# POOL's residual behind the second norm's low part, and V of the cross-attention in another PSUM bank, in the middle layers of a four-layer transformer decoder

## The diff under test

V of the cross-attention (`proj2`) goes to MIX_BANK, and is read from there; V of the self-attention stays in EV_BANK. POOL's residual (x rows plus the output bias, 128x512) of round r gets one more wait: for norm 2's low part of round r-2, which DVE computes in section x1.

```diff
 class Project16:
-    def __init__(self, kit, name, w, stream):
+    def __init__(self, kit, name, w, stream, v_bank=None):
         sb = kit.sb
         self.w, self.stream = w, stream
+        self.v_bank = EV_BANK if v_bank is None else v_bank
...
     def pe_v(self, pe, r, banks, src):
-        banks.claim(pe, r, EV_BANK)
+        banks.claim(pe, r, self.v_bank)
         for b in range(B2):
-            ins = product(pe, banks.psum[:, EV_BANK, b * DM:(b + 1) * DM],
+            ins = product(pe, banks.psum[:, self.v_bank, b * DM:(b + 1) * DM],
...
         ins.then_inc(self.v_in_psum.sem, 1)
-        banks.read(EV_BANK, self.v_ready, 1, r=r)
+        banks.read(self.v_bank, self.v_ready, 1, r=r)
...
     def dve_v(self, dve, r, psum):
...
-                psum[:, EV_BANK, b * DM:(b + 1) * DM].rearrange("p (g e d) -> p g e d", e=2, d=DK),
+                psum[:, self.v_bank, b * DM:(b + 1) * DM].rearrange("p (g e d) -> p g e d", e=2, d=DK),
...
-    def pool_residual(self, pool, r, sum_ready):
+    def pool_residual(self, pool, r, sum_ready, *quiet):
+        for signal, n in quiet:
+            pool.wait_ge(signal.sem, signal.at(n, 1))
         pool.wait_ge(self.rows_loaded.sem, self.rows_loaded.at(r, 16))
         pool.wait_ge(sum_ready.sem, sum_ready.at(r, 0))
...
 def phase16_full(nc, tag, x, ctx_t, masks, packed, room, cols, rows):
-        proj1, proj2 = (Project16(kit, f"a{i + 1}", layer.weights_of(i), stream) for i in range(2))
+        proj1, proj2 = (Project16(kit, f"a{i + 1}", layer.weights_of(i), stream, (EV_BANK, MIX_BANK)[i])
+                        for i in range(2))
...
                 if ok(0):
-                    layer.pool_residual(pool, r, norm1.sum_ready)
+                    quiet = [(norm2.lo_ready, Back(r, 2))] if ok(-2) else []
+                    layer.pool_residual(pool, r, norm1.sum_ready, *quiet)
```

## What the kernel has to compute

```python
sa = _mha(x, x, x, tgt_mask, ...)
x = _ln(x + sa, ln1_g, ln1_b)
ca = _mha(x, enc_output, enc_output, memory_mask, ...)
x = _ln(x + ca, ln2_g, ln2_b)
ff = jax.nn.relu(x @ ff_w1 + ff_b1) @ ff_w2 + ff_b2      # 256 -> 1024 -> 256
x = _ln(x + ff, ln3_g, ln3_b)
```

## Where the time went without the edit

| | |
|---|---|
| median of 3 runs | 3434.45 us (3421.87 to 3435.01) |
| profiled execution | 3435.44 us, its span 3433.7 us |
| mean granted TensorE clock | 0.96 |
| PE / weight loads / DVE / ACT / POOL busy | 90% / 78% / 60% / 56% / 44% of the span |
| 1700 to 2900 us (middle layers): PE busy | 1144.30 of 1200 us, granted clock 1.00 |
| the same stretch: DVE / ACT / POOL busy | 972.10 / 875.44 / 649.41 us |

### Its profile

One profiled execution on the slowest core, in us unless ns is written; L12 is line 12 of the kernel. 1 busy time (PEld: TensorE's weight loads), 2 busy tenths in 40 slices (PEclk: granted clock), 3 DMA queues, 4 the chain that ended last, 5 costly groups with the idle time before them and its releaser, 6 DMA issues. The chain is left out here.

```text
span 3433.7 us, 82098 instructions
## 1 busy us (share of the span) xinstructions
PE 3076.1 (90%) x28400; PEld 2674.2 (78%) x28400; DVE 2075.7 (60%) x4306; ACT 1909.6 (56%) x7826; POOL 1493.9 (44%) x1874
## 2 busy tenths in 40 slices
PE   7999998699999999547999999999999999848886
PEld 5999998389999999536888888888888888745664
DVE  2445544244444444336877787888788878726665
ACT  2444444134444444226777777777777777616775
POOL 1223422113444444612455555555555555543444
PEclk8999999799999999768999999999999999979999
DMA  2222221311111110132222222233111111122221
GB/s 103 62 74 67 62 90 37 141 35 38 46 50 52 52 52 25 39 111 76 84 72 71 63 67 71 90 91 123 56 55 57 59 61 56 32 78 82 87 87 57
DMA packets 218094, 232.77 MB, mean 68 GB/s; under 512 B 41920, under 2 KB 183232, under 8 KB 215360
## 3 DMA queue, kind: packets, MB, share of 16 engines
q1 hardware_dynamic: 217920, 230.49, 21.2%
HBM read 148.57 MB, written 65.01 MB: 62 GB/s over the span
## 5 line engine op out<-in xcount | busy, mean ns | idle before, releaser
L1735 ACT ACTIVATE middle_stage<-middle_psum,middle_neg_max 128x128 f32<-128x128 f32 x2048 | 725.2, 389 | 350.0 <-DVE middle_neg_max L1715 349.8
L1735 ACT ACTIVATION_READ_ACCUMULATOR middle_stage<-middle_psum,middle_neg_max 128x1 f32 x2048 | 468.4, 229 | 0.0
L1715 DVE TENSOR_REDUCE middle_neg_max<-middle_psum 128x4 f32<-128x512 f32 x512 | 337.6, 681 | 66.1 <-PE middle_psum L1678 65.6
L1689 PE MATMUL middle_psum<-middle_eye,middle_stage 128*128 128x128 f32 x2048 | 322.5, 280 | 30.3 <-DVE middle_p_turned_odd L1721 20.7
L1689 PEld LDWEIGHTS middle_psum<-middle_eye,middle_stage 128*128 128x128 f32 x2048 | 230.6, 142 | 89.0 <-issue 46.5
L1644 POOL TENSOR_TENSOR middle_attended_lo<-middle_mix,middle_attended_hi 128x256 fp32r<-128x256 f32 x128 | 94.5, 738 | 327.7 <-DVE middle_attended_hi L1727 327.7
L97 PE MATMUL middle_psum<-middle_n_yt_hi,middle_w_lo 128*128 128x256 f32 x640 | 194.4, 304 | 42.6 <-DVE middle_n_yt_lo L1870 20.8
L536 POOL TENSOR_TENSOR cross_ff_hidden_lo<-cross_ff_relu,cross_ff_hidden_hi 128x256 fp32r<-128x256 f32 x128 | 100.8, 789 | 279.8 <-DVE cross_ff_hidden_hi L531 279.8
L1637 POOL COPY middle_inverse_row<-middle_inverse 128x128 f32<-128x128 f32 x256 | 68.0, 295 | 333.9 <-DVE middle_inverse L1604 299.7
L1945 POOL TENSOR_TENSOR middle_ff_hidden_lo<-middle_ff_relu,middle_ff_hidden_hi 128x256 fp32r<-128x256 f32 x256 | 186.7, 749 | 58.0 <-DVE middle_ff_hidden_hi L1939 58.0
L1721 DVE COPY middle_stage<-middle_psum 128x512 f32<-128x512 f32 x256 | 175.5, 685 | 19.6 <-PE middle_psum L1689 19.4
(11 more groups left out here) (346 smaller groups left out, 10895.5 us busy)
## 6 DMA issues: line engine op xcount, KB each, us to landing
middle_stage<-middle_a_k SPq DMA_DIRECT2D x1024, 16.0 KB, 1.8
middle_xt_hi<-x_hi SPq DMA_DIRECT2D x32, 256.0 KB, 2.8
middle_xt_lo<-x_lo SPq DMA_DIRECT2D x32, 256.0 KB, 3.0
middle_ct_hi<-context_hi SPq DMA_DIRECT2D x32, 256.0 KB, 2.9
middle_ct_lo<-context_lo SPq DMA_DIRECT2D x32, 256.0 KB, 3.1
middle_x_rows<-x_rows SPq DMA_DIRECT2D x32, 256.0 KB, 2.7
middle_mask_flags<-flags SPq DMA_DIRECT2D x128, 64.0 KB, 1.9
x_rows<-middle_n_z SPq DMA_DIRECT2D x32, 256.0 KB, 2.2
```

The costliest lines, as they stand in the source:

```text
L1689: ins = pe.transpose(banks.psum[:, TURN_BANK, x * SEQ:(x + 1) * SEQ], self.sh.p_wide[:, 4 * b + t, x, :], self.sh.eye[:])
L1715: dve.tensor_reduce(self.sh.neg_max[:, 4 * b + t, :], psum[:, SCORE_BANKS[t], :].rearrange("p (x k) -> p x k", x=4), AX_X, ALU.max, negate ...
L1735: ins = act.activation(self.sh.p_wide[:, 4 * b + t, x, :], psum[:, SCORE_BANKS[t], x * SEQ:(x + 1) * SEQ], ACT.Exp, bias=self.sh.neg_max[: ...
```

## Expected

TensorE was taken to set the pace in the middle layers. Bank and residual gains, 1.45 us a round in about 30 rounds, made 43 us, taken as 37 because some returns: 3397 us, range 3380 to 3420.

## On the chip

New time over old: 0.9887, so faster.

| | before | after |
|---|---|---|
| median | 3434.54 us (4 runs, 3421.87 to 3435.01) | 3392.88 us (4 runs, 3388.67 to 3399.61) |
| ratio, with its 95% interval | | 0.9887 [0.9862, 0.9912] |
| profiled execution: its span | 3433.7 us | 3387.0 us |
| mean granted TensorE clock | 0.960 | 0.961 |
| steady round, layer 1 (residual of round 4 to that of round 14, by ten) | 46.14 us | 44.85 us |

The kernel got faster by 41.7 us by the medians. The middle layers of the two profiled executions differ by 39.5 us; the other 7.2 us between the spans lie ahead of and behind them, in code that the change doesn't touch (5.4 us ahead and 1.8 us behind), so they are not put down to it. By their first and last instructions the middle layers of the kernel before run from 1472 to 3064 us, more than the 1500 to 2950 us given above.

The account below looks back on a forecast made before the run.

Parts of the forecast that it names:

- TensorE sets the pace: Middle layers: TensorE idles for named producers only some 54 us in 1200, so a wait removed comes off the end.
- The bank, 0.65 us a round: Cross-attention's output product no longer waits for DVE to read V out of a shared bank: 0.65 us a round.
- The residual's wait, 0.80 us a round: POOL's residual run after the second norm's low part: that ends 1.09 us earlier, closing TensorE's 0.80 us wait.
- What would return: Some gain returns as DVE and ScalarE chains in the other sections don't all move: 43 us taken as 37.
- That the low part was held up by the residual: Second norm: POOL's residual lies on DVE's low part, which takes 1.77 us in place of 0.68 undisturbed.
- The sum, 43 us less what returns, taken as 37: Both gains, 1.45 us a round in about 30 of 32 rounds, make 43 us; 37 taken, to 3397 us.
- The strongest way to the other side: TensorE's waits for norm's y and turned copy (25.1 us together) grow; residual slows DVE's third-norm sum and statistics: 3440 us.
- POOL's room: The moved residual ends by about 2405, two microseconds before POOL's next work at 2407.04.

## Looking back

### Why the prediction was right, and which of its terms were off

The forecast was 3397 us (3380 to 3420) with a chance of 0.85 for faster; measured were 3392.9 us, 1.1% faster. The main cause is that two waits of TensorE in each of about 30 rounds are gone: for DVE's low part of the second norm (20.8 us of idle time over the middle layers, now 0.3) and for DVE's read of V (13.7 us, now 0.8). A steady round went from 46.14 to 44.85 us in layer 1 and from 45.87 to 44.48 in layer 2.

**TensorE sets the pace, so what it no longer waits for comes off the end.** Right. PE was busy 1144 of the 1200 us from 1700 to 2900 and stood 52.8 us in waits for other engines, at a granted clock of 1.00 before and after, and over the middle layers the time fell by 39.5 us.

**The bank, 0.65 us a round.** This is what the forecast gave the move of the cross-attention's V to the bank of the mix: the right mechanism, a little small. Four transposes take 0.35 us to issue, and the output product behind them came 1.01 us after their start; it now comes 0.35 after. With the bank's change alone the round fell by 0.74 us, and the kernel took 3409.0 us against 3432.0. When V stayed in its new bank but TensorE was made to wait for V's read all the same, the wait was back at 13.7 us and the round at 45.55, within 0.05 us of the 45.60 without the new bank. The rows also give the rest of the 0.74: from V's first matmul to the transposes TensorE took 1.49 us and takes 1.44, as V no longer waits for ScalarE's read of Q, and the step to the output product's second matmul took 0.22 us and takes 0.20. Together with the 0.66 that is 0.73. The claim on the mix's bank cost nothing, as its last reader had ended 1.08 us before V's product.

**The residual's wait, 0.80 us a round.** This is what the forecast gave the later start of POOL's residual: the right mechanism, and the term that was mis-sized. Alone it gave 0.54 us a round in layer 1 and 0.65 in layer 2, and the kernel took 3419.7 us against 3432.0. The low part did fall from 1.77 to 0.69 us, and TensorE's hidden product did start at once, 0.12 us behind the matmul ahead of it where it had been 0.92; its own matmuls then took 0.10 us less too. But the scores behind that product overwrite banks that ScalarE reads for its exponentials. Before, ScalarE ended at 2406.50 and the scores began at 2407.18: 0.68 us of slack, less than what TensorE gained. Now the scores start 0.14 us (layer 1, with its mask's matmuls ahead of them) or 0.05 us (layer 2) behind the last exponential, and so 0.58 and about 0.5 us behind the last hidden matmul, where 0.21 had been enough. From the last feed-forward matmul ahead of the hidden product to the scores TensorE took 2.53 us, and takes 1.99 in layer 1 and 1.90 in layer 2 (medians of ten rounds each): 0.53 and 0.62 less, which is nearly the whole of the 0.54 and 0.65. Over the middle layers the scores' wait for ScalarE grew from 15.0 to 26.1 us; with the bank's change alone it stayed at 16.0.

**What would return.** The forecast took 6 us off, for DVE and ScalarE chains in other sections that would not all move. It named no wait, and the place was another: what returned did so at the scores right behind the hidden product. The rows of ScalarE in the same stretch show the slack of 0.68 us.

**That the low part was held up by the residual** was read from one overlap, and is shown now. Before, 30 low parts ran into the residual and took 1.76 to 1.78 us; with the residual behind them none did. With the residual computed twice, once at its old place and once behind the wait, the low part took 1.78 us again and the kernel 3414.0 us, 5 us from that with the bank alone (3409.0) at the same round of 45.4 us. Before, the low part started 0.06 us after the residual and ended 0.54 us after the residual's end (2404.97 to 2405.51), most of its own 0.69: it stood still rather than ran at half speed, by which under 0.1 us of it would have been left by then. All low parts of the trace that began under a POOL operation reading SBUF and were held by it ended 0.54 to 0.55 us after that operation, whether it had started 0.06 us ahead or 0.44. That is how the Trainium skill puts it on the page SBUF — State Buffer, in the section SBUF: two separate sides: the pair of ports that VectorE and GpSimd share is an exclusive lock, and whoever starts first has it for the whole instruction. The trace agrees, and shows it the other way round too: two POOL operations that began while a low part stood or ran took 1.17 and 1.18 us, not the 0.73 of others of their kind, and ended 0.58 and 0.59 us after it.

**POOL's work and its writes alone don't hold DVE up.** A fill by POOL of the same tile at the same place, reading nothing from SBUF, left the low part at 0.69 us and the kernel at 3391.6 us. That points at POOL's reading, though the fill (0.53 us) is also shorter than the residual (1.29). The same section of the Trainium skill says that a VectorE operation with two SBUF inputs contends only with a GpSimd operation that reads SBUF. The run agrees, with 0.69 us under the fill against 1.78 under the addition.

**The sum, 43 us less what returns, taken as 37.** It was added up from 1.45 us a round in 30 rounds. Measured were 41.7 by the medians. The steady rounds gained 1.29 and 1.39 us where 1.45 was counted, so 0.1 us a round returned, where the forecast had taken 0.2: what was too much for the residual was partly made up by the bank, so that the total came as near as it did is in part luck. The two parts add up in a steady round (0.74 + 0.54 = 1.28; 0.73 + 0.65 = 1.38).

**The strongest way to the other side**, that the waits for the norm's y and for the turned copy would grow, and that the residual would slow the third norm's sum, to 3440 us, didn't come about. Those waits stayed at 20.2 us (20.1 before) and 20.6 (20.7) over the middle layers. The sum took 0.69 us beneath the residual (26 times, 0.69 each), where it had taken 0.67 to 0.69 without: it reads one input from SBUF and one from PSUM.

**POOL's room.** The forecast had the moved residual end two microseconds before POOL's next work. That was the distance from the old end (2404.97 to 2407.04); behind the low part it was bound to end about 0.8 us later, and the rows after show 0.98 to 1.15 us of room in nearly all rounds. It was enough, so the slip cost nothing.

### What to carry to other kernels

Look for a DVE operation with two SBUF inputs whose duration has two values in the same trace (here 0.69 and 1.77 us). If the long ones end a fixed time after a POOL operation that reads SBUF (here 0.55 us), it is that operation that holds them. If another engine waits for the result, let POOL wait until DVE is done, and check that POOL has the room and that what it then meets reads PSUM or is not waited for. When a wait of the pacing engine is to be removed, look one step further, at the next thing this engine claims and at when its last reader ends: that slack bounds the gain (here 0.68 us, of which 0.54 and 0.65 came through in the two layers, where 0.80 was counted). Here a bank shared by two products in a row cost a wait each time, and a bank whose last reader had long ended took it away for nothing.

### What the runs showed of the hardware

The forecast had POOL's residual hold DVE's low part, but not which POOL operations do so. POOL's fill of 128x512 f32 (0.53 us) ran wholly beneath DVE's low part of the same size and left it at 0.69 us, while a POOL addition that started 0.06 us ahead of it held it to 1.78 us. DVE's sum of a PSUM and an SBUF input (0.69 us), which began beneath the same addition, was not held by it. DVE's copy out of PSUM (0.68 us) had started ahead of the addition, and neither slowed the other (the addition took 1.30 us). What a fill longer than the low part would do wasn't tried.
